# Max jobs in three places of a tile, and on both sides of the weighting, in two cross attentions

## What was changed

In the first attention the jobs that are due are issued after each of the two scores of a tile, as before, and also behind the weighting; the pace is counted in thirds of a tile instead of halves, and the last job is due after the same 354 tiles. In the second attention the jobs of a tile are split: the first half (rounded down) stays between the scores and the weighting, and the rest comes behind the weighting; a tile in which the sums of a unit are totalled keeps all of them ahead. VectorE's `add_up` moves with it. There, too, a max job is issued only when it fills its slot (two maxima in the even slot, one in the odd) or ends the unit, where before the goal of a tile could cut it.

```diff
--- before.py
+++ after.py
@@ -641,8 +641,7 @@
     JOBS.append((NU0 - 1, None, 0))
     last_of = [-1] + [max(k for k, (v, n, _) in enumerate(JOBS) if v == u and n is not None) for u in range(1, NU0)]
     LEAD = 10
-    STEPS = 2 * TILES
-    LAST = STEPS - 2 * KT - 6
+    LAST = 3 * (TILES - KT) - 9
 
     with nc.Block() as block:
         @block.tensor
@@ -722,21 +721,24 @@
             pe.wait_ge(zer, 1)
 
             nc.tensor.matmul(acc, zeros[:, 0:P], zeros[:], start=True, stop=True)
-            done = 0
-            while done < LEAD:
-                max_job(done)
-                done += 1
+            def max_jobs(done, step):
+                stop = min(len(JOBS), LEAD + step * (len(JOBS) - LEAD) // LAST)
+                while done < stop:
+                    max_job(done)
+                    done += 1
+                return done
+
+            done = max_jobs(0, 0)
             for T0 in range(TILES):
                 u, t = divmod(T0, KT)
                 if t == 0:
                     pe.wait_ge(shift_ready[u % 2], 64 * (u // 2 + 1))
                 for b in range(2):
                     score(T0, b)
-                    while done < min(len(JOBS), LEAD + (2 * T0 + b + 1) * (len(JOBS) - LEAD) // LAST):
-                        max_job(done)
-                        done += 1
+                    done = max_jobs(done, 3 * T0 + b + 1)
                 if T0 >= 1:
                     weigh(T0 - 1)
+                done = max_jobs(done, 3 * T0 + 3)
             weigh(TILES - 1)
 
         @block.vector
@@ -1410,17 +1412,19 @@
 
     JOBS = []
 
-    def maxima(u, n, stop):
-        while n < stop:
-            w = min(2 - len(JOBS) % 2, stop - n)
+    def maxima(u, n, stop, end):
+
+        w = min(2 - len(JOBS) % 2, end - n)
+        while n < stop and n + w <= stop:
             JOBS.append(("max", u, n, w))
             n += w
+            w = min(2 - len(JOBS) % 2, end - n)
         return n
 
     for C in range(2):
         JOBS.append(("key", C, 0, 0))
     for c in range(NC):
-        maxima(0, 8 * c, 8 * c + 8)
+        maxima(0, 8 * c, 8 * c + 8, 8 * c + 8)
         if c + 2 < NC:
             JOBS.append(("key", c + 2, 0, 0))
     JOBS.append(("shift", 0, 0, 0))
@@ -1433,7 +1437,7 @@
             if u + 1 < NU1:
                 goal = min(NM, -(-NM * (t + 1) // (KT - 5 if f == 0 else KT - 2)))
                 if n < NM:
-                    n = maxima(u + 1, n, goal)
+                    n = maxima(u + 1, n, goal, NM)
                     if n == NM:
                         JOBS.append(("shift", u + 1, 0, 0))
                 ahead = KEY_RING - NC
@@ -1448,6 +1452,11 @@
                 JOBS.append(("total", u - 1, 0, 0))
             until.append(len(JOBS))
     JOBS.append(("total", NU1 - 1, 0, 0))
+    first = []
+    for T0 in range(TILES):
+        start = until[T0 - 1] if T0 else prelude
+        total_here = T0 >= KT and T0 % KT == 1
+        first.append(until[T0] if total_here else start + (until[T0] - start) // 2)
     key_job = {c: k for k, (kind, c, _, _) in enumerate(JOBS) if kind == "key"}
     shift_job = {u: k for k, (kind, u, _, _) in enumerate(JOBS) if kind == "shift"}
     total_job = {u: k for k, (kind, u, _, _) in enumerate(JOBS) if kind == "total"}
@@ -1535,11 +1544,14 @@
                 if t == 0:
                     pe.wait_ge(shift_ready[u % 2], 32 * (u // 2 + 1))
                 score(T0)
-                while done < until[T0]:
+                while done < first[T0]:
                     job(done)
                     done += 1
                 if T0 >= 1:
                     weigh(T0 - 1)
+                while done < until[T0]:
+                    job(done)
+                    done += 1
             weigh(TILES - 1)
             job(done)
 
```

## The program it belongs to

```python
# first: 16 heads of 8; second: 8 heads of 64, with a mask over the context
q = heads(layernorm(x) @ Wq); k = heads(context @ Wk); v = heads(context @ Wv)
scores = einsum('bhid,bhjd->bhij', q, k) * scale
attn = softmax(where(mask, scores, -max), axis=-1)
out = einsum('bhij,bhjd->bhid', attn, v) @ Wo
x = x + tanh(g) * out
```

## Where the time went without the edit

| quantity | value |
|---|---|
| time, median of 3 runs (lowest to highest) | 3225.78 us (3225.57 to 3232.21) |
| profiled execution: its own time, its span | 3228.08 us, 3226.3 us |
| TensorE (PE) busy | 2618.9 us, 81% of the span |
| VectorE (DVE) busy | 2302.9 us, 71% |
| ScalarE (ACT) busy | 1586.8 us, 49% |
| first attention's exponentials, first to last start | 174.8 to 1246.1 us |
| first attention's max reductions, first to last start | 167.0 to 1139.5 us |
| second attention's exponentials, first to last start | 1630.5 to 2714.8 us |

### One profiled run, no edit

The page is one execution under the profiler, slowest core; times in us unless marked ns, Lnnn a source line. Parts: engine busy times, 40 slices in busy tenths (PEclk is TensorE's granted clock), DMA queues, the critical chain, the costliest instruction groups (busy, mean ns, idle before and its releaser), DMA issues. The chain is left out here.

```text
span 3226.3 us, 39147 instructions
## 1 busy us (share of the span) xinstructions
PE 2618.9 (81%) x15252; PEld 880.7 (27%) x15252; DVE 2302.9 (71%) x3129; ACT 1586.8 (49%) x1698; POOL 77.7 (2%) x118
## 2 busy tenths in 40 slices
PE   5678888888888887787799999899999997279817
PEld 3111111111111112563133333333333333122215
DVE  4988888888888811124788899789888964345373
ACT  3857767777677795224034444344444443223402
POOL 2000000000000000000100000000000000000000
PEclk7589999999999998899589999999999998557758
DMA  7300000000000000105100000000000000100001
GB/s 163 96 1 1 1 1 1 1 1 1 1 1 1 1 1 10 53 6 199 42 1 1 21 25 1 4 21 25 4 21 25 1 7 34 44 22 1 10 0 33
DMA packets 42182, 71.32 MB, mean 22 GB/s; under 512 B 7951, under 2 KB 27898, under 8 KB 40240
## 3 DMA queue, kind: packets, MB, share of 16 engines
q1 hardware_dynamic: 38320, 50.12, 5.0%
q0 software_dynamic: 3104, 17.38, 1.8%
q10 hardware_dynamic: 576, 1.33, 0.2%
HBM read 45.43 MB, written 23.29 MB: 21 GB/s over the span
## 5 line engine op out<-in xcount | busy, mean ns | idle before, releaser
L776 DVE TENSOR_REDUCE cmax<-bank 128x1 f32<-128x493 f32 (+1 forms) x973 | 845.2, 920 | 124.7 <-PE bank L667 123.5
L810 ACT ACTIVATE probs<-bank 128x1024 f32<-128x1024 f32 (+1 forms) x816 | 788.4, 1021 | 295.9 <-PE bank L679 295.0
L1635 ACT ACTIVATE probs<-scores,pen 128x1024 f32<-128x1024 f32 (+1 forms) x408 | 454.4, 1114 | 575.2 <-PE scores L1509 557.2
L1594 DVE TENSOR_TENSOR sums<-sums,probs 128x1024 f32<-128x1024 f32 (+1 forms) x400 | 487.0, 1217 | 49.8 <-ACT probs L1635 46.5
L1575 DVE TENSOR_REDUCE cmax<-maxps 128x1 f32<-128x493 f32 (+1 forms) x682 | 503.6, 776 | 21.3 <-PE maxps L1489 17.7
L667 PE MATMUL bank<-K,Q 50*128 50x493 bf16 x1456 | 366.3, 383 | 147.9 <-DVE cmax L776 147.9
L1523 PE MATMUL acc<-probs,Vs 128*64 128x512 f32 (+1 forms) x1632 | 445.8, 625 | 0.8 <-ACT probs L1635 0.8
L691 PE MATMUL bank<-probs,V 128*9 128x512 f32 (+1 forms) x3264 | 439.6, 611 | 3.6 <-ACT Oraw L789 3.1
L679 PE MATMUL bank<-Q,K 50*128 50x512 bf16 (+1 forms) x1632 | 342.5, 391 | 11.3 <-ACT probs L810 7.8
L1489 PE MATMUL maxps<-k,q 64*128 64x493 bf16 x832 | 183.2, 399 | 41.3 <-DVE cmax L1575 29.8
L1506 PE MATMUL scores<-qH,kH 64*128 64x512 f32 x816 | 207.0, 503 | 2.6 <-DMA shift<-negmT 2.6
(11 more groups left out here) (269 smaller groups left out, 2133.3 us busy)
## 6 DMA issues: line engine op xcount, KB each, us to landing
v_dram<-vb SPq DMA_DIRECT2D x12, 1024.0 KB, 4.1
K<-k_parts_dram SPq DMA_DIRECT2D x36, 200.1 KB
Vs<-v_dram POOLq DMA_DIRECT2D x4, 1664.0 KB, 6.7
Vs<-v_dram POOLq DMA_DIRECT2D x4, 1600.0 KB, 6.6
e_w<-in_L_ffn_w SPq DMA_DIRECT2D x16, 256.0 KB, 5.9
ctx_sb<-in_ctx SPq DMA_DIRECT2D x1, 2400.0 KB
ctx_sb<-in_ctx SPq DMA_DIRECT2D x12, 192.0 KB, 3.7
k_parts_dram<-k_parts SPq DMA_DIRECT2D x6, 384.0 KB, 7.4
```

The costliest lines, as they stand in the source:

```text
L776: nc.vector.tensor_reduce(cmax[:, u % 2, n:n + w], mp[:, bank_of(k):bank_of(k) + w, 0:MW], AX.X, ALU.max).then_inc(maxed, 1)
L810: nc.scalar.activation(probs[0:kn, T0 % 2, 2 * b:2 * b + 2, :], sp2[0:kn, n % 2, :, :], ACT.Exp, scale=scale).then_inc(probs_ready, 1)
L1594: ins = nc.vector.tensor_tensor(sums[0:kn], sums[0:kn], pr, ALU.add)
L1635: nc.scalar.activation(probs[0:kn, T0 % PROBS, :, :], sp2[0:kn, T0 % 2, :, :], ACT.Exp, bias=T["pen"][0:kn, 1, t:t + 1], scale=scale).then ...
```

## On the chip

New time over old: 0.9699, so faster.

The kernel takes 3134.35 us (median of 4 runs, 3130.72 to 3137.35) against 3228.99 us for the kernel before in the same comparison (3225.57 to 3242.02): a ratio of 0.9699, 95% interval 0.9668 to 0.9730, or 3% faster. The span of the profiled execution went from 3226.3 to 3130.3 us, 96.0 us less.

What follows compares the result with a forecast made beforehand. VectorE, fed by in-order TensorE, was taken to pace the first attention, though not full, and a full TensorE the second. Savings of 50 + 25 + 5 = 80 us gave 3145 us, range 3090 to 3205 us.

Steps and rivals of the forecast that it cites:

- The forecast for the first attention: First cross attention: spreading jobs over three places takes VectorE from 88% to about 93% busy, saving about 50 us.
- The window read beforehand: First attention: 200 us in its middle, VectorE busy 176.25 us and ScalarE 144.12 us, basis of the 88%.
- The step that failed there: First attention: bursts of two jobs meet only two slots; over three places jobs come about one at a time, 2.73 a tile.
- The bound of 113 us: First attention: the saving if VectorE were full, against about 50 us forecast.
- a job on either side of the weighting: Second attention: should return about 2 to 3% of some 970 us with jobs, 25 us.
- wider reductions: Second attention: about 125 narrow pairs become wide, 1.18 us against 1.26; some 10 us of VectorE's time, 5 us counted.
- half of which would show: Second attention: of some 10 us of VectorE's time saved by full-width slots, perhaps half shows, 5 us in the sum.
- The way to a slower kernel that was named: Job behind the weighting delays the next scores, feeding ScalarE later: 0.07 us on some 700 tiles, about 3275 us; slower: 0.13.
- The tail: First attention's end after the max jobs: bound by ScalarE, claimed to stay as it was.

## Looking back

### Why the prediction was right in size and partly wrong in its reason

The main cause of the 94.6 us: in the first cross attention TensorE issues in order, and before the change it had a weighting and a score in a row between two places for max jobs (each one or two matmuls into one of two slots, which a VectorE reduction then empties). In the trace before, 1.89 us passed from the start of one job's matmul to the end of the next one's, while the filled slots kept VectorE busy for 1.61 us, and VectorE stood 0.32 us. With a place between the weighting and the next scores this stretch is 1.67 us, and the gap 0.10 us. That is 0.22 us less in a tile, 56 us in the 256 tiles with three jobs. The stage fell from 964.7 to 904.4 us, and TensorE's idle time ahead of max matmuls by 60.5 us (147.9 to 87.4). It was shown by moving the places alone: two places a tile, on either side of the weighting, gave 899.0 us; two places that leave a score and the weighting in a row gave 955.3 us.

The forecast for the first attention was 50 us, by VectorE going from 88% to 93% busy. That held: 60.3 us measured. It named the weighting between two jobs as the loss, though not the score that stands in a row with it. The window read beforehand was fuller than the rest: from 280 to 900 us VectorE was busy 86.4% (535.8 of 620 us) before and 92.2% (571.9 us) after, and 1 - 86.4/92.2 is 6.3% or 61 us of the stage.

The step that failed there is the reason for three places: that jobs must come about one at a time. They need not. With two places and the same bursts, moved to either side of the weighting, the kernel took 3162.29 us; with the three places alone it took 3163.52 us. What counts is the longest stretch of other work between two places, not the size of a burst. The kernels do not tell this apart from a narrower reading, that no score may stand in a row with the weighting between two places.

The bound of 113 us, for a VectorE that is never idle, was rightly not expected. In the trace after, a tile with three jobs, that is four or five maxima, takes 2.43 or 2.96 us at the median (256 tiles; 2.65 and 3.18 before). VectorE's own work for three jobs is 2 x 0.66 + 1.18 = 2.50 or 0.66 + 2 x 1.18 = 3.02 us by mean durations, and 0.08 us less for each that follows another at once, as the records overlap; with the gap of 0.10 us that is the tile's time. So those tiles are full but for that gap. A tile with two jobs takes 1.93 us both before and after, the time of ScalarE's two exponentials (800 of them were busy 773.2 us before), and there VectorE waits.

For the second attention 25 us were forecast from a job on either side of the weighting, and 5 us from wider reductions; 25.0 us came in sum. Both steps failed in their reason. The places alone saved 21.6 us, but not by an even feed in all tiles: the 251 tiles with max jobs alone gained nothing (609.8 to 616.6 us), and the tiles that make a key, with the tile behind each, fell from 270.3 to 244.5 us. There the weighting had stood behind a key matmul that waited for VectorE; now it fills that wait. With the split in the key tiles alone the stage fell by 20.4 us. VectorE's adding up of exponentials moved along with the weighting, and what either brings by itself stays open.

The widths were taken as 10 us saved on VectorE, half of which would show. The saving came: this attention's max reductions, taken together, were busy 503.6 us before and 496.2 us with the widths alone, 506.9 us with the places alone and 497.7 us with both, so 7.4 and 9.2 us less. That half of it shows is the step that failed. The widths alone made the stage 22.2 us longer, and the kernel took 3248.36 us, ratio 1.0069. The term had put TensorE's side at nothing: an odd max matmul costs TensorE a turn of about 0.2 us, and the new widths make 67 more such turns, some 13 us. That is worked out from counts and from the times of tiles, and not tried by itself; the other 9 us stay open. On top of the places the widths bring 3.4 us (1062.7 to 1059.3), near the 5 us meant, so the term came out near its size by luck. A reason for the difference, argued from the timeline and not tried: a single max matmul behind the weighting runs beside the first scores of the next tile, as here in the timeline of the kernel after (L1498 is the max matmul, L1515 the scores):
```profile
2201.31 0.38 PE L1498 MATMUL maxps<-k,q 64*128 64x493 bf16 x1
...
2201.32 0.60 PE L1515 MATMUL scores<-qH,kH 64*128 64x512 f32 x2
```

The way to a slower kernel that was named, TensorE waiting for a reduction just before the scores, did not come: its idle time ahead of max matmuls fell. The tail, said to stay, changed by 2.1 us. Of the 96.0 us by which the profiled span fell, 85.3 lie in the two stages that were to gain, where 80 were forecast; 8.3 us lie ahead of and behind the attentions, where the change does nothing, and are luck.

TensorE's order is what makes all this matter. The Trainium skill says in "TensorE: Matmul & The Clock Gate", section "The mechanism", that matmuls start and end strictly in program order. The trace before agrees: the weighting, whose last exponential had ended at 604.38 us, started at 606.80 us only, after the job ahead of it had waited 0.86 us. In "Perfetto Trace Analysis", section "Optimization Strategy", it says that a gap that keeps coming back can mean too few buffers. Here the gap of 0.32 us fell to 0.10 us with the same two slots, by order alone.

### What to carry to other kernels

When one engine issues in order for several consumers, measure the longest stretch of its other work between two feeds of the fullest consumer, set it against what the filled buffers last, and cut that stretch first. Here two feeds in the right places did as well as three. An operation that must wait for another engine belongs behind independent work, not ahead of it. Fewer, wider operations for one engine can cost more on the engine that really bounds the stage, so try such a change apart from the others.

### What the runs showed of the hardware

Matmuls of 64 rows on the two halves of the array run side by side: one or two take 0.37 us, three 0.58 us. So an odd one costs a turn of about 0.2 us (with the wider jobs alone, a tile with two took 2.35 us at the median and one with three 2.55), which fits that the kernel with fewer but wider max jobs, and nothing else changed, was the slowest of all (3248.36 us).

A max reduction of 493 columns out of PSUM lasts 0.66 us in its record, but in a row the next VectorE instruction starts 0.58 us after it; for 986 columns it is 1.18 and 1.09 us. So two narrow ones in a row cost 0.07 us more than one wide one, and busy times of neighbours in two lines of a profile can't be added up: 334.6 + 176.7 us by shape were 503.6 us together.
